# Which steps of a half batch hold the q and k projections, and where the inverse sums are spread

## The edit

The k projection of the qc 0 half batches goes from step 17 to step 18, the first q projection of the qc 1 half batches from step 17 to step 18, and their second one from step 31 to step 2 of the half batch that follows (qc 0). The tables of statistics that were at 17 (with `behind` 1, entry 16 of `Y_MOM` is step 17) go to 18. The spread of the inverse sums (`inv_rows`) of a half batch's last pair goes from step 4 to step 5, in whose code the move of the maxima's rows (`q_rows<-max_rows`) stands ahead of it. Three waits follow the moved projection.

```diff
-PRO = {16: [("Q", 0, 0)], 17: [("K",)], 31: [("Q", 0, 1)]}
-
-PRO1 = {2: [("VT",)], 4: [("VN",)], 17: [("Q", 1, 0)], 31: [("Q", 1, 1)]}
+PRO = {16: [("Q", 0, 0)], 18: [("K",)], 31: [("Q", 0, 1)]}
+ROT1 = {2: [("Q", 1, 1)]}
+
+PRO1 = {2: [("VT",)], 4: [("VN",)], 18: [("Q", 1, 0)]}
...
-X_MOM_FIRST, X_MOM_SECOND, X_MOM = (1, 3, 5, 7), (21, 21, 24, 24), (16, 17, 26, 31)
-A_MOM, Y_MOM, F_MOM = (10, 11), (15, 16), (27, 30)
+X_MOM_FIRST, X_MOM_SECOND, X_MOM = (1, 3, 5, 7), (21, 21, 24, 24), (16, 18, 26, 31)
+A_MOM, Y_MOM, F_MOM = (10, 11), (15, 17), (27, 30)
...
-INVERT, SPREAD, SCALED = {22: 0, 4: -1}, {22: 0, 4: -1}, {25: 0, 7: -1}
+INVERT, SPREAD, SCALED = {22: 0, 4: -1}, {22: 0, 5: -1}, {25: 0, 7: -1}
...
+        if self.rot is not None and self.rot[1] == 1:
+            out += ROT1.get(s, [])
...
+    def row_of(self, a):
+
+        return self.rot[0] if a == (1, 1) and not self.alone else self.pro1 if a[0] else self.pro
...
-            eng.wait_ge(ring_read, h.base)
+            eng.wait_ge(ring_read, h.done("Q", 1, 1) if a and not h.lead else h.base)
...
+                        if h.rot is not None:
+                            eng.wait_ge(ring_full, h.done("Q", 1, 1))
                         turn_x(h.pro)
...
-                        row = h.pro1 if a[0] else h.pro
+                        row = h.row_of(a[0:2])
...
-                        eng.wait_ge(x_turned, (h.pro1 if a[0] else h.pro) * X_TURNS * 16)
+                        eng.wait_ge(x_turned, h.row_of(a[0:2]) * X_TURNS * 16)
```

## The computation

```python
q = _rope(x @ Wq, cos, sin)               # x: (8, 1024, 256) after a layer norm
k = _rope(x @ Wk, cosk, sink)             # 4 heads, each used by 4 heads of q
v = x @ Wv
scores = einsum('bhqd,bhkd->bhqk', q, k) / sqrt(256.)
o = einsum('bhqk,bhkd->bhqd', softmax(scores), v)
x = x + _layernorm(o @ Wo)
x = x + _layernorm(einsum('bsd,od->bso', _layernorm(x), ternary(W) * alpha) + bias)
```

## The kernel as it stood

| what | us |
|---|---|
| time, median of 3 | 1392.54 |
| the profiled execution: its time | 1395.69 |
| the profiled execution: its span | 1393.7 |
| PE busy | 1358.3 (97%) |
| DVE busy | 1299.4 (93%) |
| ACT busy | 1210.5 (87%) |
| POOL busy | 781.2 (56%) |
| PE idle before pv (L1260), in all | 6.1, most of it ended by ACT heads |
| PE idle before ring (L1288), in all | 2.0, most of it ended by DMA q_rows<-max_rows |
| one unit on PE, where nothing else stands in it (start of smax to start of smax) | 1.11 |
| one q projection on PE (L1458, 6 matmuls) | 1.47 |
| one row_max on DVE, mean | 1.215 |

### Its profile

The page is one execution under the profiler, slowest core; times in us unless marked ns, Lnnn a source line. Parts: engine busy times, 40 slices in busy tenths (PEclk is TensorE's granted clock), DMA queues, the critical chain, the costliest instruction groups (busy, mean ns, idle before and its releaser), DMA issues.

```text
span 1393.7 us, 32314 instructions
## 1 busy us (share of the span) xinstructions
PE 1358.3 (97%) x12616; PEld 398.1 (29%) x12616; DVE 1299.4 (93%) x1285; ACT 1210.5 (87%) x2414; POOL 781.2 (56%) x1048
## 2 busy tenths in 40 slices
PE   8899999999999999999999999999999999999997
PEld 6122222222222222222222222222222222222223
DVE  6989999999999999999999999999999999999945
ACT  3278999899998999998998999989999999999993
POOL 5632473757647475655745576474756547363343
PEclk9589999999999999999999999999999999999999
DMA  5223041611334131431316213251323413121111
GB/s 159 69 48 77 20 91 31 155 44 54 89 70 110 36 105 40 108 97 35 76 43 150 52 53 90 56 117 44 91 48 84 91 40 75 45 84 38 48 33 46
DMA packets 133323, 99.06 MB, mean 71 GB/s; under 512 B 78548, under 2 KB 119380, under 8 KB 131732
## 3 DMA queue, kind: packets, MB, share of 16 engines
q1 hardware_dynamic: 133028, 96.87, 28.3%
q10 hardware_dynamic: 144, 0.13, 0.0%
HBM read 46.01 MB, written 24.63 MB: 51 GB/s over the span
## 4 chain that ended last, share of the span: by engine, by line
PE 79%; DVE 9%; ACT 7%; issue 2%; POOL 2%; DMA 1%; SPq 1%; DVEq 0%; ACTq 0%; POOLq 0%
PE pv L1260 34%; PE smax L1238 32%; DVE row_max L1670 6%; ACT probs L1099 5%; PE ring L1494 3%; PE ring L1288 3%; PE ring L1458 3%; PE ring L1501 2%; ACT heads L1167 1%; PE ring L1440 1%; PE ring L1472 1%; ACT rot_in L1076 1%; DMA alpha_sb<-in_L_ffn_alpha 0%; DMA q_rows<-max_rows 0%; DMA inv_rows<-inv_sums_dram 0%
## 5 line engine op out<-in xcount | busy, mean ns | idle before, releaser
L1670 DVE TENSOR_REDUCE row_max<-smax 128x1 f32<-128x1024 f32 x1024 | 1188.5, 1215 | 48.3 <-PE smax L1238 43.6
L1099 ACT ACTIVATE probs<-ring 128x512 f32<-128x512 f32 x2048 | 1101.1, 598 | 96.1 <-PE ring L1288 72.8
L1288 PE MATMUL ring<-q_rows,k_rows 50*128 50x512 f16 x2048 | 639.4, 384 | 2.0 <-DMA q_rows<-max_rows 1.9
L1238 PE MATMUL smax<-k_rows,q_rows 48*128 48x512 f16 x2048 | 629.9, 388 | 9.1 <-DVE row_max L1670 6.9
L1260 PE MATMUL pv<-probs,v_cols 128*32 128x256 f32 (+1 forms) x7096 | 626.0, 425 | 6.1 <-ACT heads L1167 6.1
L1238 PEld LDWEIGHTS smax<-k_rows,q_rows 48*128 48x128 f16 x2048 | 114.8, 94 | 472.4 <-DVE row_max L1670 258.2
L1260 PEld LDWEIGHTS pv<-probs,v_cols 128*32 128x32 f32 x7096 | 139.8, 108 | 346.6 <-issue 191.7
L1288 PEld LDWEIGHTS ring<-q_rows,k_rows 50*128 50x128 f16 x2048 | 131.7, 93 | 53.5 <-ACT probs L1099 46.5
L645 POOL TENSOR_TENSOR attnT<-pairs,inv_rows 128x512 f32<-128x512 f32 x31 | 39.6, 1276 | 189.5 <-DMA inv_rows<-inv_sums_dram 189.5
L984 POOL TENSOR_SCALAR row_unit<-row_max 128x16 f32<-128x16 f32 x64 | 16.8, 262 | 148.8 <-ACT max_parts L1111 148.6
L331 POOL TENSOR_SCALAR sf_nm<-sf_bn 128x4 f32<-128x4 f32 x15 | 3.4, 228 | 88.3 <-DVE sf_bn L1665 88.3
(11 more groups left out here) (216 smaller groups left out, 996.3 us busy)
## 6 DMA issues: line engine op xcount, KB each, us to landing
q_stage_dram<-q_parts SPq DMA_DIRECT2D x48, 256.0 KB, 2.6
q_rows<-q_stage_dram SPq DMA_DIRECT2D x30, 384.0 KB, 5.4
res<-in_L_attn_x SPq DMA_DIRECT2D x16, 512.0 KB, 4.2
pairs<-heads SPq DMA_DIRECT2D x63, 128.0 KB
inv_rows<-inv_sums_dram SPq DMA_DIRECT2D x31, 256.0 KB
out<-res SPq DMA_DIRECT2D x15, 512.0 KB, 3.9
x_in<-in_L_attn_x SPq DMA_DIRECT2D x7, 1024.0 KB, 6.8
k_rows<-k_stage_dram SPq DMA_DIRECT2D x62, 96.0 KB, 3.3
```

The costliest lines, as they stand in the source:

```text
L1099: eng.activation(probs[:, s % PSLOTS, j, :], ring[:, (h.base + n) % RING, :], ACT.Exp, scale=score_unit).then_inc(ring_read, 1)
L1238: mm = eng.matmul(smax[:, side, c, :], q_rows[at:to, qc, kv * KVP + jp, qt * P:(qt + 1) * P], k_rows[at:to, kv, c * 512:(c + 1) * 512], st ...
L1288: eng.matmul(ring[:, (h.base + n) % RING, :], k_rows[at:to, g, kt * P:(kt + 1) * P], q_rows[at:to, h.qc, g * KVP + j // 2, :], start=True, ...
L1670: eng.tensor_reduce(row_max[:, g % 2, at:at + 1], smax[:, side, :, :].rearrange("p c n -> p (c n)"), AX.X, ALU.max).then_inc(max_read, 1)
```

## Measured

New time over old: 1.0466, so slower.

The changed kernel took 1458.68 us against 1393.17 us, 65.5 us more: a ratio of 1.0466, 95% interval 1.045 to 1.0482. The forecast was 1388.7 us. One of the four executions of the changed kernel took 1988.48 us at a granted clock of 0.555, and the ratio leaves it out; the other three took 1457.8 to 1458.83 us.

What follows compares the result with a forecast made beforehand. TensorE, busy 97% of the span, was taken to set the pace, so only waits could change: 5.0 + 1.8 - 3.0 = 3.8 us less, 1388.7 us, 8 in 10 between 1385.3 and 1392.3 us.

Steps and rivals of the forecast that it cites:

- The spread hardly moves, since it waits for its store anyway: Spread of the inverse sums, issued behind the maxima's rows before: its time was claimed hardly to change; no cost was put on it.
- Taking away the wait for the maxima's rows gives 1.8 us: TensorE's waits for the maxima's rows, once 1.45 us at step 8: of 2.0 us idle in all, 1.8 us taken off.
- No term for moving the statistic from step 17 to 18: The sum has no entry for this move; a statistic was described as holding VectorE 0.62 us.
- Projections in opening steps take away 5.0 us of waits for heads: Steps 18 and 2, first unit of a head group: some 21 pv waits of 0.24 us go, 5.0 of 6.1 us.
- Statistics that lose the projection beside them cost 0.2 to 0.3 us each, 3.0 us in all: Steps 16 and 31 of 7 qc 1 half batches: TensorE waits 0.2 to 0.3 us, 14 times, 3.0 us.
- the 2.0 us forecast: The moved projections' share: 5.0 us of pv waits gained, less 3.0 us for statistics without a projection.
- The prediction's own way to the other side: VectorE, steps 11 to 31, cannot catch up: unpaired statistics cost 0.62 us each, 8.7 against 6.8 us gained: 1394.4 us.

## Review

### Why the prediction was wrong

The main cause: the spread of the inverse sums was issued behind the maxima's rows, 1.6 us later in most half batches, on a path that had at most 0.4 us to spare. With only this moved, the kernel before goes from 1394.6 to 1434.1 us; with only this undone, the changed kernel goes from 1458.7 to 1416.0 us. In the changed kernel some 31 us are TensorE's waits for the first Wo job of 15 half batches (2.2 us are left when the spread is put back), and about 16 us, an estimate from the mean clocks, are the lower clock behind 10 of those waits. The two make some 3 us more than the 42.6 us that came back; that rest was not traced. The second cause is the statistic moved from step 17 to 18, which costs 18.5 us.

1. *The spread hardly moves, since it waits for its store anyway.* This is the step that failed. In 13 of the 15 half batches of the kernel before the spread left 1.84 to 1.99 us behind the reciprocal, and Wo had to wait only once (0.6 us). In the changed order it stood behind the two DMAs of the maxima's rows, which themselves waited for ScalarE's copy and took 1.34 us to issue, and it left 3.46 to 3.84 us behind the reciprocal, about 1.6 us later in those 13. Behind it hang its landing (3.6 to 4.5 us until GpSimd runs), three GpSimd instructions (3.2 us) and the first Wo job. The prediction did not follow that path to its reader. It would have found Wo starting 0.10 to 0.46 us behind GpSimd's end, where 0.10 us is what remains when TensorE waits. The waits that came of it were 1.7 to 2.4 us long, 31.2 us in all.

2. *Taking away the wait for the maxima's rows gives 1.8 us.* The wait itself went (2.0 to 0.2 us of idle), but nearly all of it had stood in two half batches. In those two it had also kept TensorE from reaching Wo too early, so that what it gave back there was lost again at Wo. In one of them it was larger than the page's idle column, too: a smax matmul that is counted as busy ran over its first part, so that a hold of about 0.6 us was listed as 0.42 us.

3. *No term for moving the statistic from step 17 to 18.* This term, left at nothing, is the second step that failed. The prediction weighed these statistics by the time they hold VectorE, 0.62 us, and not by who waits for them. The second statistic starts 7.2 us of GpSimd work, behind which the split of the maxima stands. In the kernel before, that split was mostly ready 0.9 us (in the second half of a batch, qc 1) or 1.4 us (in the first, qc 0) ahead of the transpose, of which 0.14 us remains when TensorE waits. The statistic came 1.9 us (qc 1) or 2.3 us (qc 0) later against TensorE, so 12 transposes waited 1.05 or 1.15 us each, and two in the last half batches, which had had nothing to spare, 2.3 and 3.0 us. With the statistic alone put back the kernel took 1440.2 us, 18.5 us less.

4. *Projections in opening steps take away 5.0 us of waits for heads.* Right: 6.1 us of idle before pv fell to 1.3 us. The 20 waits that went were not of one size: 13 of 0.18 us and 7 of 0.32 to 0.35 us.

5. *Statistics that lose the projection beside them cost 0.2 to 0.3 us each, 3.0 us in all.* The mechanism was right and the size too small. With the projections alone moved, 14 waits of 0.32 to 0.46 us stood behind these statistics, 5.1 us in all. So points 4 and 5 cancel, and the projections alone gave a ratio of 1.0006 (0.9994 to 1.0017) in place of the 2.0 us forecast.

6. *The clock was left out.* Its mean fell from 0.983 to 0.970. With matmuls put in place of the idle before Wo it was 0.981, and the kernel 17.2 us faster than the changed one though it did more. The Trainium skill, page "TensorE: Matmul & The Clock Gate", section "HAM oscillation — how this bites in real kernels", describes waits for data after which the array runs at half rate, so that each wait costs more than its length. The trace agrees for 10 of the 15 waits before Wo: behind an idle of 2.15 us, for one, the granted clock was 0.57 over 4 us, and a Wo job took 1.20 us in place of 0.83 us. Behind the other 5 the clock stayed at 1.00.

The prediction's own way to the other side, VectorE unable to make up for the statistics, was not what happened: it priced that loss at 8.7 us, and it was 5.1 us. Even at 8.7 us it left out both moves that cost the most.

### What to carry to other kernels

Before a DMA or a statistic is moved by one step, follow it to its last reader and write down the slack there: here at most 0.4 us at Wo and 0.7 or 1.3 us at the transpose, and the moves were worth 1.6 us and about 2 us. Do so in more than one round: a single half batch can be the odd one, as two were here. A wait that is taken away on a path shared by two chains makes TensorE arrive earlier at the next wait; compare arrival and readiness there, not only the idle that goes. Where waits of about 2 us come back in each round, reckon with the clock as well.

### What the runs showed of the hardware

- Of the 15 waits before Wo in the changed kernel (1.74 to 2.37 us), the clock fell behind 10 and stayed up behind 5, and their length does not tell them apart: it fell behind one of 1.74 us (granted 0.63 over the next 4 us) and not behind one of 2.30 us (1.00 over the next 4 us). Behind the 12 waits of 1.05 or 1.15 us before the transposes it stayed at 1.00. So the cost of one such wait is not a fixed number.
- A kernel with 210 more matmuls was 17.2 us faster than the same one that stood idle in their place.
- The clock's low stretches are seen only in short windows. Read in stretches of 12 us, the changed kernel's clock is below 0.97 at nine places between 150 and 1300 us and that of the kernel before at none, while the 40 slices of the page show a 9 there for both.
